# A chunked scan kernel: preparation of a chunk moved by some units, D*x put on TensorE, gelus of the experts in four sessions

**Trace summary.** How to read it: one execution, slowest core, us unless ns; L and a number is a source line. 1 busy time by engine, 2 the same in 40 slices (tenths; PEclk the granted TensorE clock), 3 DMA queues, 4 the chain that set the end, 5 groups by cost and what they waited for, 6 DMA issues and landing times. The chain is left out here.

```text
span 6802.2 us, 51966 instructions
## 1 busy us (share of the span) xinstructions
PE 5077.1 (75%) x13442; PEld 1739.9 (26%) x13442; DVE 5146.6 (76%) x5688; ACT 4057.8 (60%) x6764; POOL 3372.9 (50%) x2532
## 2 busy tenths in 40 slices
PE   3577777777777777777777777877777777777778
PEld 1122222222222222222222222222222222222223
DVE  4777787777877777877777877778777778777773
ACT  4566566565666565665656665656656666666553
POOL 3554545544545445455445545555555454555550
PEclk7788888898888888898888888888888888889889
DMA  5766666666766666676667666676666676666671
GB/s 158 202 181 174 180 182 181 183 175 167 196 179 173 175 179 185 184 187 180 174 169 199 177 175 180 177 182 185 184 176 173 173 194 179 180 185 178 171 200 28
DMA packets 365985, 1200.60 MB, mean 177 GB/s; under 512 B 69056, under 2 KB 70112, under 8 KB 365432
## 3 DMA queue, kind: packets, MB, share of 16 engines
q1 hardware_dynamic: 365688, 1197.29, 66.4%
HBM read 1113.13 MB, written 83.89 MB: 176 GB/s over the span
## 5 line engine op out<-in xcount | busy, mean ns | idle before, releaser
L979 POOL TENSOR_TENSOR dd<-dd,bs 128x512 f32<-128x512 f32 x2048 | 2721.9, 1339 | 2366.2 <-DMA dd<-spill 2361.9
L824 DVE TENSOR_TENSOR_SCAN pa<-pa,state,dd 128x512 f32<-128x512 f32 x2048 | 2581.7, 1278 | 739.8 <-ACT pa L595 629.2
L595 ACT ACTIVATE pa<-dd,small_s 128x512 f32<-128x512 f32 x2048 | 1381.4, 685 | 494.3 <-DMA dd<-spill 464.8
L793 DVE TENSOR_TENSOR hy<-pa,cs 128x1024 f32<-128x1024 f32 x1024 | 1245.3, 1216 | 19.0
L390 PE MATMUL ga<-tn_s,w_s 128*128 128x512 f32 x2048 | 1062.1, 658 | 39.1 <-ACT gl L581 24.0
L410 PE MATMUL gd<-hc,w_s 128*128 128x512 f32 x2048 | 1009.1, 625 | 42.4 <-DVE hc L830 42.4
L590 ACT ACTIVATE state<-pa 128x2 f32<-128x2 f32 x1024 | 170.6, 167 | 949.2 <-DVE hy L793 948.1
L390 PE MATMUL ga<-xs_s,wx_s 128*128 128x512 f32 x1024 | 585.4, 724 | 194.3 <-ACT bs L663 142.8
L382 PE MATMUL py<-hy,red_s 128*32 128x512 f32 x4096 | 625.3, 687 | 138.2 <-DVE hy L793 138.2
L390 PE MATMUL ga<-sq,mean_s 128*128 128x512 f32 x384 | 278.2, 848 | 361.8 <-ACT sq L708 191.0
L390 PEld LDWEIGHTS ga<-tn_s,w_s 128*128 128x128 f32 x2048 | 390.0, 203 | 617.4 <-issue 450.9
(11 more groups left out here) (134 smaller groups left out, 5846.1 us busy)
## 6 DMA issues: line engine op xcount, KB each, us to landing
dd<-spill SPq DMA_DIRECT2D x2048, 384.0 KB, 5.7
dd<-spill SPq DMA_DIRECT2D x2048, 128.0 KB, 7.4
spill<-v SPq DMA_DIRECT2D x128, 512.0 KB
xn_s<-in_x SPq DMA_DIRECT2D x32, 512.0 KB, 12.3
x_s<-in_x SPq DMA_DIRECT2D x32, 512.0 KB, 11.0
out_y<-fin_s SPq DMA_DIRECT2D x64, 256.0 KB, 5.5
w_s<-in_w SPq DMA_DIRECT2D x2, 2048.0 KB
hy<-in_taps SPq DMA_DIRECT2D x1, 256.0 KB
```

What stands on the lines that cost most here:

```text
L595: f(pa[:, u % 4, :], dd[:, u % SLOTS, 0, :], ACT.Exp, scale=col("A", group(u)[2])).then_inc(sem["exp"], 1)
L793: tt(hy[:, at:at + 2, :], pa[:, 2 * j % 4:2 * j % 4 + 2, :], cs[:, c % 2, :].unsqueeze(1).to_broadcast([P, 2, T]), ALU.mult).then_inc(sem[ ...
L824: nc.vector.tensor_tensor_scan(pa[:, u % 4, :], pa[:, u % 4, :], dd[:, u % SLOTS, 1, :], state_at(n if i % PER_IMAGE else None), ALU.mult, ...
L979: tt(at, at, bs[:, c % 2, :], ALU.mult).then_inc(sem["bx"], 1)
```

**Old kernel.**

| | before |
|---|---|
| measured, median of 3 | 6805.21 us (6799.81 to 6818.42) |
| the profiled execution, its time and its span | 6804.02 us, span 6802.2 us |
| TensorE busy | 5077.1 us (75%) |
| VectorE busy | 5146.6 us (76%) |
| ScalarE busy | 4057.8 us (60%) |
| GpSimd busy | 3372.9 us (50%) |
| all 2048 scans (line 824) | 2581.7 us busy; 739.8 us idle before them, 629.2 of it for ScalarE's exp |
| all 2048 products with B (line 979, GpSimd) | 2721.9 us busy; 2366.2 us idle before them, 2361.9 of it for the loads of `dd` |
| one round (from one table load behind chunk 0 to the next: 3005.29 to 3212.21 us) | 206.9 us |
| loads of `dd`, share of 16 DMA engines for all transfers | 66.4% |

**Computes.**

```python
xz = x @ W_in.T                                  # four groups of 64 channels, 128 + 128 wide
xc = silu(conv4(xz[:128]) + b_conv); z = xz[128:]
dt = softplus(xc @ Wx_dt.T @ W_dt.T + b_dt); Bm = xc @ Wx_b.T; Cm = xc @ Wx_c.T
h  = exp(dt * A) * h + dt * Bm * xc              # 16 states for each of 128 channels
y  = (sum_n(h * Cm) + xc * D) * silu(z)
yn = layernorm(y @ W_outp.T); yn = gelu(yn @ W_fc1.T + b_fc1) @ W_fc2.T + b_fc2
x1 = x + silu(bn((yn + skip * xs) @ W_out.T))
t  = layernorm(x1)                               # then the experts, on every token
out = x1 + t + sum_e combine[e] * (gelu(t @ w1[e] + b1[e]) @ w2[e] + b2[e])
```

**Modification.**

- Preparation ends earlier. X and Z go to TensorE's unit 7 (was 8); exp, cap, ln and exp of the gate to 9, 10, 11, 12 (were 11, 13, 14, 15); xc to VectorE's unit 13 (was 1 of the next chunk); DT to TensorE's 14 and ScalarE's 15 (were 2 and 3 of the next); B and C to 5 and 6. Softplus takes units 0 to 2, dt and dt*x unit 3 (was 7), and SyncE stores them at its unit 5 (was 6). v and ev lie in `v2`, so ScalarE's DT waits for the store before.
- D*x: TensorE opens `py` with a 128x128 diagonal of D times xcs; VectorE then multiplies `py` by the gate zs. VectorE's step with D and GpSimd's product with zs fall away.
- Gelus of experts 0 to 3: TensorE makes their eight products at units 3 to 11 of chunk 2, ScalarE copies each with its bias, and gelus run in place, 2 experts behind unit 8 and 2 behind unit 12. Of experts 4 to 7, two run behind unit 11 of chunk 3, two at its end as before. Each session loads the tables of gelu and of exp.
- VectorE weighs experts 0 to 3 at units 5 to 8 of chunk 3 (were 3 to 6).

```diff
-WEIGH_SLOTS = [3, 4, 5, 6]
+WEIGH_SLOTS = [5, 6, 7, 8]
+EARLY_SLOTS = [3, 4, 5, 6, 7, 9, 10, 11]
+EARLY_GELU = {8: (0, 1), 12: (2, 3)}
+LATE_GELU = {11: (4, 5)}
...
-        v, dr, ev, lnu = za[:, 0, :], za[:, 1, :], ge[:, 0, :], ge[:, 1, :]
+        dr, lnu = za[:, 1, :], ge[:, 1, :]
...
+        ev, v = v2[:, 0, :], v2[:, 1, :]
... SyncE
-                        if u == 6:
-                            if c == 2:
-                                store(1)
+                        if c == 2 and u == 6:
+                            store(1)
+                        if u == 5:
                             if on(prep(c), i):
                                 sp.wait_ge(*after("dtx", i, c))
... TensorE
-                        pe.wait_ge(*after("yd", i, (c - 1) % CH))
+                        pe.wait_ge(*after("yg", i, (c - 1) % CH))
+                        mm(py[:], diag_s[:], xcs[:, c % 2, :], start=True, stop=False)
...
+                        if c == 2 and on(1, i) and u in EARLY_SLOTS:
+                            up(c, *_early[EARLY_SLOTS.index(u)][1:])
...
+                        if on(prep_in(c), i) and u == 14:
+                            pe.wait_ge(*after("xc", i, c))
+                            to_act(c, "DT", [(wdt_s[:], xcs[:, c % 2, :])])
...
-                    if c == 2 and on(1, i):
-                        for e in range(2):
-                            up(c, e, 0)
-                            up(c, e, 1)
-                            if e == 0 and on(0, i):
-                                reduce(c, 3)
...
+                    if late and c == 2:
+                        reduce(c, 3)
... ScalarE
-                def hidden(e, m):
-                    f(hc[:, e, m, :], full(2, ("h", e, m)), ACT.Gelu, bias=col("moe_b1", 2 * e + m)).then_inc(sem["ga_evac"], 1)
+                def early_piece(n):
+                    _, e, m = _early[n]
+                    f(hc[:, e, m, :], full(2, _early[n]), ACT.Identity, bias=col("moe_b1", 2 * e + m)).then_inc(sem["ga_evac"], 1)
...
+                def gelus(c, experts, done):
+                    for e in experts:
+                        act.wait_ge(*after("ga_evac", i, (c, ("h", e, 1))))
+                        f(hc[:, e, :, :], hc[:, e, :, :], ACT.Gelu).then_inc(sem[done], 1)
...
+                        if u == 15 and on(prep_in(c), i):
+                            dt_raw = full(c, "DT")
+                            act.wait_ge(*after(f"spilt{(c + 1) % 2}", i, c))
+                            f(v, dt_raw, ACT.Identity, bias=col("b_dt"))
+                            f(ev, dt_raw, ACT.Abs, bias=col("b_dt")).then_inc(sem["ga_evac"], 1)
...
+                        if on(1, i) and u in {2: EARLY_GELU, 3: LATE_GELU}.get(c, ()):
+                            if c == 2:
+                                gelus(c, EARLY_GELU[u], "early_gelu")
+                            else:
+                                gelus(c, LATE_GELU[u], "late_gelu")
+                            act.preload_act_table_set("natural_log_exp_and_others")
... VectorE
+                            if u == 13:
+                                dve.wait_ge(*after("gate", i, c))
+                                dve.wait_ge(*after("reduced", i, (c, 0)))
+                                tt(xcs[:, c % 2, :], acc, ge[:, 1, :], ALU.mult).then_inc(sem["xc"], 1)
...
-                            stt(yg[:, (c - 1) % 2, :], xcs[:, (c - 1) % 2, :], col("D"), py[:], ALU.mult, ALU.add).then_inc(sem["yd"], 1)
+                            tt(yg[:, was, :], zs[:, was, :], py[:], ALU.mult).then_inc(sem["yg"], 1)
... GpSimd
-                            tt(yg[:, was, :], yg[:, was, :], zs[:, was, :], ALU.mult).then_inc(sem["yg"], 1)
...
-                            if u == 7:
+                            if u == 3:
                                 pool.wait_ge(*after("dt", i, c))
                                 tt(v2[:, 1, :], v2[:, 0, :], xcs[:, par, :], ALU.mult).then_inc(sem["dtx"], 1)
```

More of the change, by code:

```diff
@@ L87 @@
 _fc1 = [("F", h, m) for h in range(2) for m in range(2)]
-_up = {2: [("h", e, m) for e in range(4) for m in range(2)]}
+_early = [("h", e, m) for e in range(4) for m in range(2)]
 _late = [(n, e, m) for e in range(4, 8) for n, m in (("h", 0), ("h", 1), ("bc", 0))]
[L92 to L95, removed]
+GA_ORDER = {0: ["outp", "B", "C", "var", "X", "Z", "DT"] + _fc1,
+            1: ["wout0", "wout1", "hmean", "B", "C", "X", "Z", "hvar", "mean", "DT", "tvar"],
+            2: ["router"] + _early[:3] + ["B", _early[3], "C", _early[4], "X", "Z"] + _early[5:7] + ["outp", _early[7], "combT", "var", "DT"] + _fc1,
+            3: _late[:4] + ["B", "C", "X", "Z"] + _late[4:10] + ["DT"] + _late[10:]}
 def _ga_lag(c, n):
-    if n in ("DT", "B", "C"):
+    if n in ("B", "C"):
         return prep(c)
-    if n in ("X", "Z"):
+    if n in ("X", "Z", "DT"):
         return prep_in(c)
@@ L120 @@
     yn_aff=_pairs, skip_in=[(0, 0), (1, 0)], tail_sq=[(0, 1)], head_sq=[(0, -1)],
-    edge=[(0, -1)], xs=[(0, -1)], topk_exp=[(0, 1)], late_gelu=[(e, 1) for e in range(4, 8)],
+    edge=[(0, -1)], xs=[(0, -1)], topk_exp=[(0, 1)], late_gelu=[(e, 1) for e in range(4, 8)], early_gelu=[(e, 1) for e in range(4)],
     gd_evac=_gd, weighted=[(e, 2) for e in range(4, 8)], scan=_unit, hc_mul=_two,
-    yd=_shifted, cap=_prep_in, cap_o=[(0, 1)], sp_err=_prep, sp_round=_prep, xc=_prep, sp_sum=_prep, dt=_prep,
+    yg=_shifted, cap=_prep_in, cap_o=[(0, 1)], sp_err=_prep, sp_round=_prep, xc=_prep_in, sp_sum=_prep, dt=_prep,
     centred=[(0, 1)], centred_h=[(0, -1)], o=[(0, 1)], x1=[(0, 1)], tn=[(0, 1)], xn=[(0, -1)], topk=[(k, 1) for k in range(TOPK_STEPS)],
-    bx=_ahead, yg=_shifted, zs=_prep, dtx=_prep, yn=_pairs, fin=[(0, 1)],
+    bx=_ahead, zs=_prep, dtx=_prep, yn=_pairs, fin=[(0, 1)],
     xt=[(0, -1)], xr=[(0, 1)], stored=[(0, 2), (1, 2)],
@@ L218, in build @@
         sele_s, ident_s = sb("sele_s", [PARTS * NE, NE, P], BF16), sb("ident_s", [P, P], BF16)
+        diag_s = sb("diag_s", [P, P])
         wo_mean = sb("wo_mean", [P, 1])
@@ L377, in reduce @@
                     if k == 0:
[L379 removed]
+                        pe.wait_ge(*after("yg", i, (c - 1) % CH))
+                        mm(py[:], diag_s[:], xcs[:, c % 2, :], start=True, stop=False)
                     for q in range(4):
                         n = c * UNITS + 4 * k + q
[L382 removed]
+                        ins = mm(py[32 * q:32 * q + 32, :], red_s[:, k, :], hy[:, n % RING, :], start=False, stop=(k == 3))
                     ins.then_inc(sem["reduced"], 1)
@@ L484, in one @@
                             late_piece(LATE_SLOTS.index(u))
-                        if on(prep(c), i) and u == 2:
-                            pe.wait_ge(*after("xc", i, c))
-                            to_act(c, "DT", [(wdt_s[:], xcs[:, par, :])])
+                        if c == 2 and on(1, i) and u in EARLY_SLOTS:
+                            up(c, *_early[EARLY_SLOTS.index(u)][1:])
+                        if on(prep(c), i) and u == 5:
+                            to_act(c, "B", [(wb_s[:], xcs[:, par, :])])
                         if on(prep(c), i) and u == 6:
-                            to_act(c, "B", [(wb_s[:], xcs[:, par, :])])
-                        if on(prep(c), i) and u == 7:
                             to_act(c, "C", [(wc_s[:], xcs[:, par, :])])
-                        if on(prep_in(c), i) and u == 8:
+                        if on(prep_in(c), i) and u == 7:
                             if c == 2:
@@ L524, in one @@
                                 reduce(c, 3)
-                    if on(0, i) and not (c == 2 and on(1, i)) and not (c == 0 and late):
+                    if on(0, i) and not (late and c in (0, 2)):
                         reduce(c, 3)
@@ L532, in one @@
                             down(0, n)
[L533 to L536, removed]
             rounds(pe, one)
@@ L614, in one @@
                             exp((c + 1) % CH, u + 2 - UNITS)
-                        if on(prep_in(c), i) and u == 11:
+                        if on(prep_in(c), i) and u == 9:
                             act.wait_ge(*after("ga_evac", i, (c, "Z")))
@@ L622, in one @@
                             f(sq2[:, 0, :], y, ACT.Square).then_inc(sem["ga_evac"], 1)
-                        if on(prep_in(c), i) and u == 14:
+                        if on(prep_in(c), i) and u == 11:
                             act.wait_ge(*after("cap", i, c))
                             f(ge[:], ge[:], ACT.Ln, bias=col("one")).then_inc(sem["ln_g"], 1)
-                        if on(prep_in(c), i) and u == 15:
+                        if on(prep_in(c), i) and u == 12:
                             act.wait_ge(*after("ln_g", i, c))
@@ L649, in one @@
                             late_piece(LATE_SLOTS.index(u - 1))
+                        if c == 2 and on(1, i) and u - 1 in EARLY_SLOTS:
+                            early_piece(EARLY_SLOTS.index(u - 1))
                         if on(prep(c), i):
```

(50 more changed lines are left out.)

6 lines of the change are left out of this document (removed).

**Forecast.** VectorE was taken to set the pace, 76% busy and idle about 50 us of a 206.9 us round. Gains 8 + 2 + 6 less 4 made 12 us a round, times 33 about 400 us: 6400 us, range 6200 to 6640.

**Effect.** Slower: a run takes 0.69% more time than it did.

The changed kernel takes 6857.38 us (6841.87 to 6861.87, 5 runs); the kernel before took 6805.21 us (6794.90 to 6818.42, 5 runs). The ratio is 1.0069, 95% interval 1.0050 to 1.0089: slower by 0.7%.

A forecast was written before the change was run, and what follows sets the result against it.

The forecast's parts named there:

- two exps in advance cover some 4 us of VectorE's work: Inside chunks 2 and 3: ScalarE's lead hides most of each session's 4.5 us, leaving 1 to 1.5 us each, 4 in all.
- What the sessions give back: Ends of chunks 2 and 3: gelus moved away shorten VectorE's waits there, about 8 us and about 2 us a round.
- The table loads: In the three added sessions on ScalarE: two loads of 1.28 us each, part of about 4.5 us a session.
- Seam of chunk 2, a gain of 8 us: End of chunk 2: eight of twelve gelus leave, so VectorE's wait of 14.90 us nears chunk 0's 6.86 us.
- Seam of chunk 3, a gain of 2 us: End of chunk 3: two gelus of four stay, so VectorE's wait of 5.02 us shrinks by about 2 us.
- The store, a gain of 6 us: Store issued four units earlier: GpSimd's 9.50 us hole mostly closes, saving VectorE some 2 us a seam, about 6 us.
- D*x shortens no step: D*x on TensorE: one VectorE operation replaces one, GpSimd is spared one, TensorE pays four products a round; no gain counted.
- VectorE's own work: VectorE's busy time over a round: the forecast sum holds no term for a change in it.
- The way to the other side: Mid-chunk: sessions and in-order waits stall exps, eating the gain, near 6880 us; slower had chance 0.05.

**Why the prediction was wrong.**

The main cause of the loss is the three gelu sessions inside chunks 2 and 3, put on top of the moved preparation. Taking the sessions alone out of the changed kernel gives 6572.80 us, 284.6 us less. On the old preparation the same sessions gain 38 us. The six kernels, as ratios to the kernel before:

| | gelus as before | products early, gelus at the seams | products early, sessions in the chunks |
|---|---|---|---|
| old preparation | 1 | 0.983 | 0.978 |
| moved preparation and D*x | 0.984 | 0.965 | 1.007 (the change) |

The moved preparation and the gelus' part are each a gain of some 2% alone; together they lose 0.7%.

Where the time goes shows when VectorE's idle time is sorted by the scan that follows it, here as means of 27 rounds from the middle of each trace, in us. "Seams" are the waits ahead of the second and third scan (units 1 and 2) of the chunk that follows chunk 2 or chunk 3; "inside" is all else between the third scan of chunk 2 and the seam of chunk 3.

| | before | old preparation, gelus at the seams | old, sessions | moved, gelus at the seams | moved, sessions (the change) |
|---|---|---|---|---|---|
| inside chunks 2 and 3 | 7.4 | 4.6 | 12.8 | 7.6 | 19.0 |
| seams behind chunks 2 and 3 | 22.3 | 20.9 | 10.8 | 18.9 | 15.5 |
| the rest | 16.6 | 16.5 | 16.3 | 10.7 | 11.0 |
| VectorE busy | 161.1 | 161.9 | 163.0 | 162.7 | 163.9 |
| a round | 207.4 | 203.9 | 202.9 | 199.9 | 209.3 |

The sum that was forecast was a gain of 8 + 2 + 6 - 4 = 12 us a round. Measured is a loss of 1.9 us.

- **The step that failed: "two exps in advance cover some 4 us of VectorE's work", and so 4 us for three sessions.** They cost 11.4 us inside the chunks (7.6 to 19.0 us), 3.8 us each, and 8.2 us even on the old preparation. A session keeps ScalarE for 4.6 us. The lead of two exps covers the scans' input alone, and not all of that: on the old preparation, where VectorE waits only for exps of dt*A, the session behind unit 12 made it wait 5.60 us. The moved preparation makes VectorE wait in order for other results of ScalarE as well: the gate's exp of unit 9 at unit 10, that of unit 12 at unit 13. Before, the exp of unit 11 was wanted at 13 and that of unit 15 in the next chunk. The session behind unit 8 stands right ahead of the first of these hand-overs, and costs 4.8 us there (4.1 to 8.9 us a round at the cap) against 2.0 us on the old preparation. Shifting it by one unit gave 6853.57 us, no change: the wait at the cap fell by 129 us and rose by 61 at xc and 47 at the scans.
- **What the sessions give back was taken as settled too.** On the old preparation they take 10.1 us a round off the two seams, more than the 8.2 us that they cost inside. On the moved one they take 3.4 us off, for 11.4 us. Of the 10 us a round that separate the two cases some 3 us lie inside the chunks and 7 us at the seams.
- **The table loads were undersized.** They were taken as 1.28 us each, and most of it was to vanish under VectorE's work. With copies in place of the gelus inside the chunks, so with no switch, the kernel took 6490.09 us: 367 us less for 192 loads, 1.9 us each.
- **Seam of chunk 2, a gain of 8 us: right.** Its waits went from 17.4 to 8.8 us.
- **Seam of chunk 3, a gain of 2 us: wrong.** Its waits went from 4.9 to 6.6 us. The wait has moved from the weighting to the first softplus step, whose exp ScalarE does only behind the gelus of the seam and which in VectorE's list stands ahead of the product with the gate and the product with C. With that step put behind them the kernel took 6761.97 us, 95 us less, and the two seams waited 11.6 us in place of 15.5 us.
- **The store, a gain of 6 us: about half of it came by the path that was named.** The scans' wait for GpSimd's products went from 109.2 to 10.2 us, 3 us a round. The hole in GpSimd's work behind the store, which was to close for the most part, was 9.50 us in a round of the kernel before and 6.98 us in one of the changed kernel. The moved preparation and D*x alone took 6710.08 us against 6818.71 us, 109 us or 3.4 us a tile; no run moves the store by itself. With all parts in, the rest of the round lost 5.6 us of idle time (16.6 to 11.0 us), by other waits as well; that this comes near the 6 us is luck.
- **D*x shortens no step: right.** Alone it took 6794.26 us against 6816.29 us, 0.3% less.
- **A term put at nothing: VectorE's own work.** It is busy 2.7 us a round longer; the cap of the gate's exp alone takes 66.6 us more in the run.
- **The way to the other side was named.** That the sessions and the in-order waits for xc, DT and the early products stall ScalarE in mid-chunk was put at 6880 us, and 6857.38 us was measured. Slower got a chance of 0.05. The diff moved the hand-overs closer and put blocks of 4.6 us between them, and that could be read before: each new hand-over lies one unit behind its producer, 3.2 us (206.9 us a round over 64 units).

What stays open: why the sessions give back so much less at the seams of the moved preparation. DT now ends at ScalarE's unit 15 and may keep it from entering the seam early, and the softplus step stands at the head of VectorE's list there; no run moves either in the kernels with and without sessions. Nor does a run move a single hand-over back: that the session behind unit 8 costs more because of the cap rests on the rows.

**What to carry to other kernels.**

A lead of some units in one stream (here the exps) protects only that stream. Before a block is put into an in-order engine's list, look for every other result that another engine wants from it within the block's length, and count the block nearly in full where the distance is shorter than the block. A block moved away from a seam also pays only what the seam gives back: look what else waits there. Two rearrangements that each gain can lose together; time them one by one. When a releaser's wait vanishes from one row, look whether it stands in another with the same releaser before it is called saved.

**What the runs showed of the hardware.**

In this trace short SBUF operations of VectorE stretch beside GpSimd. The cap took 0.69 us at 3002.54 us and 2.86 us at 3105.31 us, where GpSimd had started a sum of its own just ahead:

```profile
3105.27 2.34 POOL L1004 TENSOR_TENSOR fin_s<-x_s,tn_s 128x1024 f32<-128x1024 f32 x1
3107.58 2.94 POOL L983 TENSOR_TENSOR dd<-dd,bs 128x512 f32<-128x512 f32 x2
```

The cap ended at 3108.17 us, about 0.6 us behind the end of that sum, as if it had waited for it and then ran. A cast of 32 elements behind it took 1.25 us, 0.17 us in the kernel before. Over the run the cap went from 716 ns to 1236 ns in the mean, 66.6 us more, and that cast (line 957) to 53.9 us from 5.5 us; other steps became shorter, and VectorE's work grew by 70.0 us in all. The Trainium skill, page "SBUF — State Buffer", section "SBUF: two separate sides", says that VectorE, in a 2-port mode or with two inputs in SBUF, and GpSimd share a port pair by an exclusive lock, and that the one that comes second blocks for the whole instruction of the other; this row agrees.

A table switch shows in ScalarE's list as 1.28 us, and the next operation starts 1.30 us after the load did (3098.99 and 3100.29 us). The Trainium skill, page "ScalarE: Activation LUTs", section "What ACT_TABLE_LOAD costs", adds a drain of about 1.38 us to each switch; this trace has none, and the measurement decides. What a load cost the kernel, 1.9 us, is more than its own 1.28 us; the rest shows as waits of VectorE.

TensorE's mean granted clock in the profiled runs was 0.862 with the change, 0.884 with the gelus at the seams and 0.896 without switches inside the chunks. It doesn't go by the length of the run alone: D*x alone, 6794.26 us, had 0.874 to 0.878, and the shorter run with the softplus step put back, 6761.97 us, had 0.867 to 0.872. What is cause and what is effect these runs don't tell.
